# A two-layer graph attention kernel: layer 1's scaled rows on VectorE at the end of the mask stage, the skip rows one step later, layer 2's scale chain spread over two tiles

## The chip, the core and the metric

The kernel runs on one core of a Trainium2 chip. The metric is the device time of one execution in microseconds (us), median of three runs. One execution was also profiled; its rows are what this document reads. TensorE is called PE here as in the rows (PEld is its weight load), VectorE is DVE, ScalarE is ACT, GpSimd is POOL, and SP is the engine whose queue issues most DMAs.

## The reference

Two graph attention layers over 3125 nodes and 103125 edges (each node also has an edge to itself), with a residual and a layer norm behind them.

```python
def transformer_conv(x, src, dst, Wq, bq, Wk, bk, Wv, bv, Ws, bs, H, C, concat):
    q, k, v = ((x @ W + b).reshape(n, H, C) for W, b in ((Wq, bq), (Wk, bk), (Wv, bv)))
    alpha = einsum('ehc,ehc->eh', q[dst], k[src]) / sqrt(C)
    p = exp(alpha - segment_max(alpha, dst)[dst])
    out = segment_sum(p[:, :, None] * v[src], dst) / (segment_sum(p, dst) + 1e-16)
    out = out.reshape(n, H * C) if concat else out.mean(axis=1)
    return out + x @ Ws + bs
h = relu(transformer_conv(x, src, dst, ..., H=4, C=128, concat=True))
out = transformer_conv(h, src, dst, ..., H=2, C=128, concat=False)
return layernorm(x + out)
```

## The kernel before, in words

The edges become a dense matrix of 3125 x 3125 logarithms of edge counts (the mask), so that each layer is dense attention with the mask added to the scores. There are four stages, one after the other, each in a block of its own; a block ends when all engines and their waited DMAs have ended.

**The mask stage** (`mask_and_projections`) goes through 87 batches `b`. For each pair of batches DVE writes two one-hot tiles (`hots`, L799), PE multiplies them into counts (L978), ACT takes the logarithm (L563), and SP stores it to DRAM (L543). Between the batches PE and ACT also make layer 1's keys and values in 53 units (L941 to L958, L582, L584), from batch 13 on. A few batches carry other work on DVE: the edge lists (L777 to L788), the power-of-two scales of layer 1's weights, and at batches 13 and 14 a bound for the hidden rows: `h_row` (L832 to L838) and its inverse power of two `h_up` (L840). POOL then multiplies three tiles of 512 columns by `h_up` (L711): `v_back`, `Ws` and `bs` of layer 1. ACT waits for those three before the key units of heads 2 and 3, because `h_up` lies in the room of their keys. At the end DVE clears the first mask row in seven pieces (L867), and SP waits for its last stores (L549).

**Layer 1's attention** (`attention`) has 25 tiles `t` of 125 rows, each with 4 heads `h`, and each head has 7 steps `k`; every engine runs its own list in this order, and semaphores tie them. Per step PE computes the scores of a later piece (L1830), transposes part of the exponentials (steps 0 to 2, L1856), and sums values (L1871, L1873); at step 2 `values` waits until DVE has taken the head before out of PSUM (`s_sum`). DVE per step takes the head before out of PSUM at step 1 (`value_sum`, L1654 and L1656), adds the mask to a score piece and takes its maximum (L1616), splits a transposed piece (L1629), clears pieces of the next mask row (L1602, in heads 0 to 2 alone) and does one small step of the row weights. ACT does the exponentials in three parts (L1529) and casts; POOL makes the low halves of the weights (L1423) and finishes the rows (L1431 to L1438).

Once a tile, PE transposes the finished rows of the tile before into the bank `B_skip` (head 0, step 4, L1848), ACT and DVE read them (L1514, L1705), and PE then writes the skip product `x @ Ws` into the same bank at head 0, step 6 (L1837). DVE adds `bs` to it at the end of head 1, step 0 (L1776); POOL's row finish of head 0 waits for that.

In tile 1 DVE also runs `scale_step`: twelve dependent operations on 128 x 256 rows that give layer 2's weight scales, one per step in steps 0 to 6 of head 0 and 0 to 4 of head 1. POOL multiplies layer 2's weights by them in tiles 2 to 4, one weight a tile (`weights_scaled` at head 1, L1451; `weights_back` at head 2, L1457).

**Layer 2** has its projections (`projections2`) and the same `attention` with 2 heads.

Of the kernel before, what the change touches and what calls it, by code (L numbers as in the profile page):

```python
# [19 lines left out]
F32 = mybir.dt.float32  # L20
# [3 lines left out]
ALU = mybir.AluOpType  # L24
# [4 lines left out]
TP = 125  # L29
NT = N // TP  # L30
C = 128
H1, H2 = 4, 2
# [21 lines left out]
STEPS2 = 12  # L54
H_UP = 2.0 ** 3
SPLIT_TILE = 10
PRODUCTS = ((0, 0), (0, 1), (1, 0))
ROUND_UP = 1.03125
# [21 lines left out]
PAIRS = 2  # L80
LARGEST_AFTER, BOUNDS_AT, SCALE_AFTER, ROOT_AT, KV_FROM, CHECK_AFTER = 1, 2, 5, 6, 13, 31
HIDDEN_AT, SECOND_AT, ROW_AT = 13, 16, 8
SLOTS_AFTER, LISTS_AT = (11, 17, 23, 29), (13, 19, 25, 31)
# [233 lines left out]
def mask_and_projections(nc, x, src, dst, Wk, bk, Wv, bv, Wq, bq, Ws, bs,  # L317
# [3 lines left out]
    with ExitStack() as ctx:  # L321
# [3 lines left out]
        def sem(name):  # L325
            return ctx.enter_context(nc.semaphore(name))
# [16 lines left out]
        abs_bs, h_row = (k_room[:, 2 * N + i * H1 * C:2 * N + (i + 1) * H1 * C] for i in range(2, 4))  # L343
        h_up = abs_bs
        minus = sb("minus_ident", [C, C], F16)
# [37 lines left out]


        ends_i = hot[0:CP, 1, 0:4 * CG * CE].bitcast(I32).rearrange("p (a n) -> p a n", a=2)
        ends_f = ends_i.bitcast(F32)
# [13 lines left out]

        s_last = sem("chunk_ends_loaded")
        s_x, s_wk, s_bias, s_late = (sem(n) for n in ("x_loaded", "weights_loaded", "bias_loaded", "late_loaded"))
        s_ident0, s_ident, s_minus, s_const = (sem(n) for n in ("ident_zeroed", "ident_ready", "minus_ready", "const_ready"))
        s_dve = sem("dve_chain")
        s_xtp, s_xt = sem("xT_in_psum"), sem("xT_ready")
        s_below, s_chunkp, s_chunk = sem("chunks_below_ready"), sem("chunks_counted"), sem("first_chunk_ready")
        s_probe = [sem(f"probe{n}_loaded") for n in range(WG)]
        s_start = sem("start_ready")
        s_got = [[sem(f"window_{end}{n}_loaded") for n in range(WG)] for end in ("dst", "src")]
        s_list, s_lp = sem("edge_values_ready"), sem("edge_values_in_psum")  # L410
# [9 lines left out]
        s_abs_skip, s_skip_bound = sem("skip_weights_abs_ready"), sem("skip_bound_in_psum")  # L420
        s_h_scaled = sem("hidden_rows_scaled")
        s_h_row, s_h_colp, s_h_top = sem("hidden_bound_row_ready"), sem("hidden_bound_in_psum"), sem("hidden_bound_ready")
# [78 lines left out]
        with nc.Block() as block:  # L501
# [51 lines left out]
            def _(act):  # L553
# [12 lines left out]
                def unit(m, part):  # L566
# [9 lines left out]
                    if kind == "K":  # L576
                        h = t // NP
                        if h >= H1 - 2:
                            act.wait_ge(s_parts, 6)
                            act.wait_ge(s_h_scaled, 3)  # L580
                            act.wait_ge(s_h_colp, 1)
                        ins = act.activation(to[part], psum, ACT.Identity, bias=bk_sb[:, h:h + 1])  # L582
                    else:
                        ins = act.copy(to[part], psum)  # L584
# [57 lines left out]
            def _(pool):  # L642
# [65 lines left out]
                pool.wait_ge(s_parts, 6)  # L708
                pool.wait_ge(s_h_row, 4)
                for to, up in ((L["v_back"][:, :], h_up), (L["Ws"][:, 0, :], h_up), (L["bs"], h_up[0:TP, :])):  # L710
                    pool.tensor_tensor(to, to, up, ALU.mult).then_inc(s_h_scaled, 1)  # L711


                pool.wait_ge(s_parts, 6)
                pool.wait_ge(s_cnt, NBAT)
# [6 lines left out]
            def _(dve):  # L722
# [85 lines left out]
                for b in range(NBAT):  # L808
# [26 lines left out]
                    if b == HIDDEN_AT + 1:  # L835

                        dve.wait_ge(s_h_row, 2)
                        dve.tensor_scalar(h_row.bitcast(I32), h_row.bitcast(I32), EXPONENT, None, ALU.bitwise_and).then_inc(s_h_row, 1)  # L838
                        dve.wait_ge(s_h_row, 3)
                        dve.tensor_scalar(h_up.bitcast(I32), h_row.bitcast(I32), -1, INVERSE_UP, ALU.mult, ALU.add).then_inc(s_h_row, 1)  # L840
# [25 lines left out]
                for a, b in CUTS:  # L866
                    dve.scalar_tensor_tensor(first_mask[:, a:b], first_mask[:, a:b], STEEP, first_mask[:, a:b],  # L867
                                             ALU.mult, ALU.min).then_inc(s_cleared, 1)
                dve.wait_ge(s_cleared, NP)

                dve.wait_ge(s_many, 1)
# [340 lines left out]
def attention(nc, layer, H, KC, L, mask_dram, ident, s_seen, done=(), hT_dram=None, hT=None, second=None, bv2=None, xres=None, y=None, stats=None, out=None,  # L1212
# [6 lines left out]
    with ExitStack() as ctx:  # L1219
# [113 lines left out]
        with nc.Block() as block:  # L1333
# [73 lines left out]
            def _(pool):  # L1407
# [58 lines left out]
                def tile(t, i, parity):  # L1466
                    for h in range(H):
# [8 lines left out]
                        if exists(tn):  # L1476
                            low_parts(s + 1, hn)
                        if layer == 1 and h == 1 and 2 <= t <= 4:
                            weights_scaled((0, 2, 1)[t - 2])
                        if layer == 1 and h == 2 and 2 <= t <= 4:  # L1480
                            weights_back(t - 2, (0, 2, 1)[t - 2])
                        if layer == 2 and h == 1 and exists(t + 1):
# [112 lines left out]
            def _(dve):  # L1595
# [143 lines left out]
                def tile(t, i, parity):  # L1739
                    for h in range(H):  # L1740
                        s = t * H + h
                        for k in range(NP):
# [16 lines left out]
                            weights(s, h, k)  # L1759
                            if layer == 1 and t == 1 and h * NP + k < STEPS2:  # L1760
                                scale_step(h * NP + k)
                            if layer == 2:
# [5 lines left out]
                                for row in NORMS_AT.get((t, h, k), ()):  # L1768
                                    normed_rows(row)
                            if k == 0 and h == 1:  # L1770
                                dve.wait_ge(s_sp, t + 1)
# [37 lines left out]
            def _(pe):  # L1809
# [83 lines left out]
                def tile(t, i, parity):  # L1893
                    for h in range(H):
                        s = t * H + h
                        for k in range(NP):
# [15 lines left out]
                            if layer == 1 and k == 4 and h == 0 and not is_first(t):  # L1912
                                rows_transposed(t - 1)
                            if k == 6 and h == 0:
                                skip_product(t)
# [38 lines left out]
```

## Time and profile before

| what | value |
| --- | --- |
| median of 3 runs | 1842.06 us (1839.79 to 1844.08) |
| the profiled execution | 1843.3 us, of which its span is 1841.3 us |
| busy in the span | PE 1742.8 us (95%), DVE 1561.1 (85%), ACT 1262.7 (69%), POOL 1175.7 (64%) |
| mean granted clock of PE | 0.980 of full speed |
| mask stage | from 0 to about 229 us |
| layer 1's attention | from about 229 to about 1223 us |

The busy time of an engine is counted from its own rows; PE's matmuls overlap, so a small gap between two of them can be hidden in their modelled ends. For PE the distance from one start to the next is therefore read as well as the idle time that a row names.

### The profile page before, as it was taken

What the parts mean: (1) busy time and instruction counts of PE and PEld (TensorE: products, weight loads), DVE (VectorE), ACT (ScalarE), POOL (GpSimd) and SP (SyncE); (2) the same over time, 40 slices, a digit from 0 to 9 for tenths busy, and PEclk for the clock granted to TensorE, in tenths of its full rate; (3) what the DMA queues carried; (4) which work ended last, traced back from release to release, by engine and by line L of the source; (5) the groups of instructions that cost most, each with busy time, mean ns of one, the idle gap of its engine ahead of it and who ended that gap; (6) DMA issues with size and microseconds to landing.
All of it is one profiled execution on the core that took longest, in us unless ns stands there. A gap on an engine that the chain in (4) does not pass through costs nothing. (4 is left out here: it accounts for less than half of the span.)

```text
span 1841.3 us, 45045 instructions
## 1 busy us (share of the span) xinstructions
PE 1742.8 (95%) x15000; PEld 1301.7 (71%) x15000; DVE 1561.1 (85%) x4538; ACT 1262.7 (69%) x2093; POOL 1175.7 (64%) x1464
## 2 busy tenths in 40 slices
PE   3779899999999999999999999989899999999997
PEld 2556567777777777777777777756677777677776
DVE  7999889888888888888888888835798898989896
ACT  4479877777777777777777777732467676667675
POOL 4300056887777776777777777733477777767776
PEclk9799999999999999999999999989899999999999
DMA  6768857776787777778777787582499999989996
GB/s 165 220 189 255 241 129 152 152 155 153 150 163 155 161 153 150 154 159 159 160 153 150 160 158 158 122 233 60 98 172 183 181 180 169 173 175 188 173 184 110
DMA packets 753665, 301.76 MB, mean 164 GB/s; under 512 B 655864, under 2 KB 734076, under 8 KB 750185
## 3 DMA queue, kind: packets, MB, share of 16 engines
q1 hardware_dynamic: 752266, 296.96, 76.9%
q8 instruction: 124, 2.03, 0.5%
q0 software_dynamic: 640, 1.63, 0.3%
q14 instruction: 107, 0.87, 0.2%
q10 hardware_dynamic: 528, 0.26, 0.0%
HBM read 93.63 MB, written 47.83 MB: 77 GB/s over the span
## 5 line engine op out<-in xcount | busy, mean ns | idle before, releaser
L1423 POOL TENSOR_TENSOR prob_parts_l<-prob_l,prob_parts_l 125x512 f16<-125x512 f32 x600 | 720.6, 1232 | 13.4 <-ACT prob_parts_l L1538 13.4
L1529 ACT ACTIVATE prob_l<-prob_l,neg_max_l 125x1024 f32<-125x1024 f32 (+1 forms) x450 | 521.0, 1160 | 6.4 <-DVE neg_max_l L1624 6.1
L1830 PE MATMUL score_l<-room,QT_l 128*128 128x512 f16 (+2 forms) x2100 | 512.2, 353 | 1.4 <-DVE scale_rows L1796 1.2
L1544 ACT CAST probT_l<-transposed_l 128x375 f16<-128x375 f32 x450 | 213.0, 473 | 412.1 <-PE transposed_l L1856 412.1
L1871 PE MATMUL output_l<-V,prob_flipped_l 128*128 128x256 f16 x2400 | 459.9, 273 | 4.1 <-DMA prob_flipped_l<-prob_parts_l 4.1
L1873 PE MATMUL output_l<-V,prob_flipped_l 128*128 128x128 f16 x2400 | 427.9, 219 | 0.0
L1616 DVE CUSTOM_DVE_ANT_0 prob_l<-score_l,mask_even 125x512 f32<-125x512 f32 (+2 forms) x546 | 333.2, 614 | 87.1 <-PE score_l L1830 84.9
L1616 DVE CUSTOM_DVE_ANT_0 prob_l<-score_l,mask_odd 125x512 f32<-125x512 f32 (+2 forms) x504 | 308.2, 613 | 80.9 <-PE score_l L1830 78.7
L1538 ACT CAST prob_parts_l<-prob_l 125x1024 f16<-125x1024 f32 x300 | 309.2, 1032 | 0.1
L1871 PE MATMUL output_l<-V,probT_l 128*128 128x256 f16 x1350 | 272.8, 274 | 3.8 <-DVE probT_l L1629 1.9
L1871 PEld LDWEIGHTS output_l<-V,prob_flipped_l 128*128 128x128 f16 x2400 | 233.8, 97 | 55.5 <-issue 5.4
L1629 DVE TENSOR_TENSOR probT_l<-transposed_l,probT_l 128x375 f16<-128x375 f32 x450 | 244.6, 544 | 22.4 <-ACT probT_l L1544 14.7
L1830 PE MATMUL score_l<-KT,QT_l 128*128 128x512 f16 (+2 forms) x1050 | 257.4, 356 | 3.0 <-DVE piece_max_l L1616 3.0
L1873 PEld LDWEIGHTS output_l<-V,prob_flipped_l 128*128 128x128 f16 x2400 | 234.5, 98 | 28.4
L1830 PEld LDWEIGHTS score_l<-room,QT_l 128*128 128x128 f16 x2100 | 187.3, 98 | 91.3 <-issue 17.3
L1873 PE MATMUL output_l<-V,probT_l 128*128 128x128 f16 x1350 | 247.7, 219 | 0.0
L1411 POOL CAST QT_l<-q_now_l 128x125 f16<-128x125 f32 x150 | 43.6, 290 | 297.1 <-ACT q_now_l L1503 297.1
L1856 PE MATMUL transposed_l<-ident,prob_l 125*128 125x125 f32 (+1 forms) x1350 | 219.8, 271 | 7.4 <-ACT prob_l L1529 6.2
L1856 PEld LDWEIGHTS transposed_l<-ident,prob_l 125*128 125x128 f32 (+1 forms) x1350 | 172.1, 140 | 57.1 <-ACT prob_l L1529 4.0
L1871 PEld LDWEIGHTS output_l<-V,probT_l 128*128 128x128 f16 x1350 | 131.4, 97 | 81.4 <-DVE probT_l L1629 36.4
L1602 DVE SCALAR_TENSOR_TENSOR mask_even<-mask_even 125x512 f32<-125x512 f32 (+2 forms) x168 | 151.1, 899 | 0.0
L1873 PEld LDWEIGHTS output_l<-V,probT_l 128*128 128x128 f16 x1350 | 132.1, 98 | 24.0 <-issue 0.3
(217 smaller groups left out, 2388.4 us busy)
## 6 DMA issues: line engine op xcount, KB each, us to landing
mask_scratch<-log SPq DMA_DIRECT2D x87, 420.0 KB
mask_even<-mask_scratch SPq DMA_DIRECT2D x25, 448.0 KB
mask_odd<-mask_scratch SPq DMA_DIRECT2D x24, 448.0 KB
mask_odd<-mask_scratch SPq DMA_DIRECT2D x12, 896.0 KB
mask_even<-mask_scratch SPq DMA_DIRECT2D x12, 896.0 KB
prob_flipped_l<-prob_parts_l SPq DMA_TRANSPOSE x600, 3.1
hT_scratch<-rowsT_l SPq DMA_DIRECT2D x24, 250.0 KB, 3.5
mask_odd<-mask_scratch SPq DMA_DIRECT2D x12, 471.2 KB
```

Of the source, the lines that this page charges most:

```text
L1411: pool.tensor_copy(QT[:, u, 0, 0:TP], q_now[:, u, :]).then_inc(s_qh, 1)
L1423: pool.tensor_tensor(parts[0:TP, 1, a:b], prob[:, h % 2, a:b], parts[0:TP, 0, a:b], ALU.subtract).then_inc(s_flo, 1)
L1529: act.activation(e, e, ACT.Exp, bias=neg_max[:, h % 2:h % 2 + 1], accum_out=total[:, h % 2, c:c + 1]).then_inc(s_exp, 1)
L1538: act.copy(parts[0:TP, 0, a:b], prob[:, h % 2, a:b]).then_inc(s_fhi, 1)
L1544: act.copy(probT[:, q, 0, 0:n, 0:TP], flipped_in_psum(h, q, n)).then_inc(s_hi, 1)
L1602: dve.scalar_tensor_tensor(piece, piece, STEEP, piece, ALU.mult, ALU.min).then_inc(s_cleared, 1)
L1616: dve.tensor_tensor_reduce(out=prob[:, h % 2, a:b], in0=score_bank(h, p)[0:TP, 0:b - a], in1=mask[parity][:, a:b], scale=1.0, scalar=-3.0e ...
L1629: dve.tensor_tensor(probT[:, q, 1, 0:n, 0:TP], flipped_in_psum(h, q, n), probT[:, q, 0, 0:n, 0:TP], ALU.subtract).then_inc(s_t, 1)
L1830: last = pe.matmul(score_bank(h, p)[:, 0:b - a], QT[:, h % 2, i, :], KT[:, h, j, a:b], start=n == 0, stop=n == len(PRODUCTS) - 1)
L1856: last = pe.transpose(flip_bank(h, q)[0:w, i * TP:(i + 1) * TP], prob[:, h % 2, b * C:b * C + w], ident[0:TP, 0:TP])
L1871: pe.matmul(O[:, 0:2 * C], hi, V[:, b, h, :, :].rearrange("p a c -> p (a c)"), start=start, stop=False, skip_group_check=True)
L1873: return pe.matmul(O[:, 0:C], lo, V[:, b, h, 0, :], start=False, stop=stop, skip_group_check=True)
```

## The change

In the mask stage `h_up` moves into a part of the edge lists' tile (`rel`) that is free from batch 44 on, and is computed there instead of at batch 14. The three multiplications by it leave POOL and stand on DVE behind the clearing of the first mask row. ACT's key units of heads 2 and 3 wait for `h_up` itself (`s_h_row` at 4) instead of the products.

In layer 1 the skip product moves from head 0, step 6 to head 1, step 0 on PE, and its addition from head 1, step 0 to head 1, step 1 on DVE. Layer 2 keeps its places.

The twelve scale steps move from tile 1's heads 0 and 1 to head 3: steps 0 to 5 in tile 1, the other six in tile 2. POOL's multiplications of layer 2's weights move one tile later, to tiles 3 to 5.

```diff
+SKIP_AT, SKIP_ADDED = {1: (1, 0), 2: (0, 6)}, {1: 1, 2: 0}
+H_UP_AT = 44
...
-        h_up = abs_bs
...
+        rel_left = [rel[:, kind, :, :].rearrange("e n two -> e (n two)").bitcast(F32) for kind in range(2)]
+        h_up = rel_left[0][:, 0:H1 * C]
...
-                            act.wait_ge(s_h_scaled, 3)
+                            act.wait_ge(s_h_row, 4)
...
-                pool.wait_ge(s_parts, 6)
-                pool.wait_ge(s_h_row, 4)
-                for to, up in ((L["v_back"][:, :], h_up), (L["Ws"][:, 0, :], h_up), (L["bs"], h_up[0:TP, :])):
-                    pool.tensor_tensor(to, to, up, ALU.mult).then_inc(s_h_scaled, 1)
...
+                    if b == H_UP_AT:
+                        dve.wait_ge(s_hot, b // PAIR * 2)
                         dve.wait_ge(s_h_row, 3)
                         dve.tensor_scalar(h_up.bitcast(I32), h_row.bitcast(I32), -1, INVERSE_UP, ALU.mult, ALU.add).then_inc(s_h_row, 1)
...
                 dve.wait_ge(s_cleared, NP)
+                dve.wait_ge(s_h_row, 4)
+                for to, up_to in ((L["Ws"][:, 0, :], h_up), (L["v_back"][:, :], h_up), (L["bs"], h_up[0:TP, :])):
+                    ins = dve.tensor_tensor(to, to, up_to, ALU.mult)
+                link(ins)
...
-                        if layer == 1 and h == 1 and 2 <= t <= 4:
-                            weights_scaled((0, 2, 1)[t - 2])
-                        if layer == 1 and h == 2 and 2 <= t <= 4:
-                            weights_back(t - 2, (0, 2, 1)[t - 2])
+                        if layer == 1 and h == 1 and 3 <= t <= 5:
+                            weights_scaled((0, 2, 1)[t - 3])
+                        if layer == 1 and h == 2 and 3 <= t <= 5:
+                            weights_back(t - 3, (0, 2, 1)[t - 3])
...
-                            if layer == 1 and t == 1 and h * NP + k < STEPS2:
-                                scale_step(h * NP + k)
+                            if layer == 1 and h == 3 and 1 <= t <= 2 and k < STEPS2 // 2:
+                                scale_step((t - 1) * STEPS2 // 2 + k)
...
-                            if k == 0 and h == 1:
+                            if h == 1 and k == SKIP_ADDED[layer]:
                                 dve.wait_ge(s_sp, t + 1)
...
-                            if k == 6 and h == 0:
+                            if (h, k) == SKIP_AT[layer]:
                                 skip_product(t)
```

## Rows read from the trace of the kernel before

**Rows 1.** Waits of all engines: waiter, releaser, us in total, times, longest.

```profile
DVE prob_l L1616 <- PE score_l L1830: 163.6, 238, 2.3
...
PE mask_banks L978 <- DVE hot L799: 36.3, 20, 7.0
...
DVE rel L788 <- ACT rel L557: 2.3, 2, 1.9
```

**Rows 2.** Timeline of POOL, 62 to 100 us: start, duration, instruction, idle before.

```profile
74.32 2.37 POOL L711 TENSOR_TENSOR v_back<-v_back,room 128x512 f32<-128x512 f32 x1 [11.82 <-DVE room L840]
...
79.62 1.13 POOL L711 TENSOR_TENSOR bias_room<-bias_room,room 125x512 f32<-125x512 f32 x1
```

**Rows 3.** Timeline of DVE, 62 to 110 us.

```profile
75.66 3.05 DVE L799 TENSOR_TENSOR hot<-col_iota,rel 128x3840 bf16<-128x3840 f16 x1
78.63 1.18 DVE L777 TENSOR_SCALAR V<-V 128x256 f32<-128x256 int32 x1
79.84 1.06 DVE L778 TENSOR_SCALAR V<-V 128x256 f32<-128x256 f32 x1
...
83.64 2.15 DVE L799 TENSOR_TENSOR hot<-col_iota,rel 128x3840 bf16<-128x3840 f16 x1
...
96.04 0.29 DVE L778 TENSOR_SCALAR V<-V 128x256 f32<-128x256 f32 x1
```

**Rows 4.** Timeline of DVE, 0 to 62 us: a multiplication of the moved ones' shape.

```profile
49.26 0.69 DVE L295 TENSOR_TENSOR Wv_sb<-Wv_sb,room 128x512 f32<-128x512 f32 x1
```

**Rows 5.** Timeline of DVE, 195 to 245 us: the first operation of layer 1's attention.

```profile
228.94 0.07 DVE L1778 MEMSET QT_l<- 128x12 f16 x1 [5.18 <-PEq L501]
```

**Rows 6.** Waits of SP's queue, 0 to 240 us.

```profile
SPq L549 <- DMA mask_scratch<-log: 3.6, 1, 3.6
```

**Rows 7.** Timeline of PE, 600 to 642 us: heads 0 to 3 of tile 9.

```profile
607.33 1.10 PE L1837 MATMUL skip_rows_l<-Ws_sb,xT 128*125 128x512 f32 x2
608.27 0.66 PE L1830 MATMUL score_l<-room,QT_l 128*128 128x384 f16 x3
608.76 0.48 PE L1856 MATMUL transposed_l<-ident,prob_l 125*128 125x125 f32 x3
...
611.11 0.48 PE L1856 MATMUL transposed_l<-ident,prob_l 125*128 125x125 f32 x3
611.60 0.27 PE L1871 MATMUL output_l<-V,probT_l 128*128 128x256 f16 x1
...
618.28 0.48 PE L1856 MATMUL transposed_l<-ident,prob_l 125*128 125x125 f32 x3
...
629.98 0.48 PE L1856 MATMUL transposed_l<-ident,prob_l 125*128 125x125 f32 x3
630.30 0.27 PE L1871 MATMUL output_l<-V,probT_l 128*128 128x256 f16 x1
```

**Rows 8.** Timeline of DVE, 600 to 642 us, the same tile.

```profile
610.25 0.68 DVE L1776 TENSOR_TENSOR skip_l<-skip_rows_l,bias_room 125x512 f32<-125x512 f32 x1
...
611.16 0.29 DVE L1656 TENSOR_TENSOR summed_l<-output_l,summed_l 125x128 f32<-125x128 f32 x1
...
629.79 0.29 DVE L1656 TENSOR_TENSOR summed_l<-output_l,summed_l 125x128 f32<-125x128 f32 x1
```

**Rows 9.** Timeline of ACT, 600 to 625 us: ends of the third exponentials.

```profile
607.36 0.19 ACT L1529 ACTIVATION_READ_ACCUMULATOR prob_l<-prob_l,neg_max_l 125x1 f32 x1
...
617.77 0.19 ACT L1529 ACTIVATION_READ_ACCUMULATOR prob_l<-prob_l,neg_max_l 125x1 f32 x1
```

**Rows 10.** Timeline of PE, 293 to 301 us: tile 1, head 1.

```profile
297.14 0.54 PE L1856 MATMUL transposed_l<-ident,prob_l 125*128 125x125 f32 x3 [0.73 <-DVE probT_l L1629]
298.55 0.27 PE L1871 MATMUL output_l<-V,probT_l 128*128 128x256 f16 x1 [0.87 <-DVE summed_l L1656]
```

**Rows 11.** Timeline of DVE, 281 to 320 us: scale steps in tile 1.

```profile
284.62 0.49 DVE L1659 TENSOR_SCALAR scale_rows<-scale_rows 128x256 int32<-128x256 int32 x1
...
293.73 1.25 DVE L1682 TENSOR_SCALAR scale_rows<-scale_rows 128x256 int32<-128x256 int32 x1
```

More of the change, by code:

```diff
@@ L401, in mask_and_projections @@
         s_last = sem("chunk_ends_loaded")
+        s_probe = [sem(f"probe{n}_loaded") for n in range(WG)]
+        s_got = [[sem(f"window_{end}{n}_loaded") for n in range(WG)] for end in ("dst", "src")]
         s_x, s_wk, s_bias, s_late = (sem(n) for n in ("x_loaded", "weights_loaded", "bias_loaded", "late_loaded"))
@@ L406, in mask_and_projections @@
         s_below, s_chunkp, s_chunk = sem("chunks_below_ready"), sem("chunks_counted"), sem("first_chunk_ready")
-        s_probe = [sem(f"probe{n}_loaded") for n in range(WG)]
         s_start = sem("start_ready")
-        s_got = [[sem(f"window_{end}{n}_loaded") for n in range(WG)] for end in ("dst", "src")]
         s_list, s_lp = sem("edge_values_ready"), sem("edge_values_in_psum")
@@ L420, in mask_and_projections @@
         s_abs_skip, s_skip_bound = sem("skip_weights_abs_ready"), sem("skip_bound_in_psum")
-        s_h_scaled = sem("hidden_rows_scaled")
         s_h_row, s_h_colp, s_h_top = sem("hidden_bound_row_ready"), sem("hidden_bound_in_psum"), sem("hidden_bound_ready")
```

## The prediction

> **What bounds the kernel now.** I read the waits of all engines first. In the attention DVE waits 163.6 us for PE's scores, and PE waits for DVE in very few rows [rows 1]: PE sets the pace there, so an edit counts only where it takes away or adds a gap on PE. In the mask stage it is the other way round: PE waits 36.3 us in 20 gaps for DVE's one-hot tiles, while DVE's own waits for ACT come to 2.3 us [rows 1]. There DVE sets the pace, and any delay of a DVE operation moves the stage's end.
>
> Then I read the timelines at the three places that the diff touches, and PE's whole timeline from start to start, since its modelled ends cover small gaps. From 244 to 1223 us nearly every group of matmuls begins at the same distance behind its forerunner in all tiles. Three exceptions matter here. At head 1, step 2 the value sums begin 0.49 us behind the transposes (611.11 to 611.60), in other heads 0.32 (629.98 to 630.30) [rows 7]; that gap of 0.17 us stands in 24 of the 25 tiles. In the remaining one, tile 1, the same head has two long gaps [rows 10]. And there are some scattered waits for transposing DMAs, which the change does not touch.
>
> **Part A, the mask stage.** POOL's three multiplications run from 74.32 to 80.75 us [rows 2]. Three DVE operations in that stretch are long: 3.05 us where the same one takes 2.15 later; 1.18 and 1.06 where one of that shape takes 0.29 [rows 3]. That is 0.90 + 0.89 + 0.77 = 2.56 us of delay on the engine that sets the pace, and it goes with POOL's multiplications. What is late next? DVE's only waits behind this place are the two for ACT's list (2.3 us) [rows 1], and ACT's list is made from PE's transposes, which stand in PE's order behind counts that waited for DVE. So the chain moves as a whole, and I take 2.5. Bounds: 0, if those waits swallow it, and 2.56.
>
> SBUF — State Buffer in the Trainium skill (section "SBUF: two separate sides") says that VectorE and GpSimd share one pair of ports as a lock: whoever begins first holds it for a whole instruction, and the other stands still. The trace agrees in kind. By the rule each of three multiplications could hold DVE for its full length; taken as 1.13 us, that of the shortest [rows 2], this would be an estimate of 3.4 us in place of 2.56. The measured delay decides.
>
> What is added: three multiplications on DVE behind its last clearing. The nearest row, same shape and operands, has 0.69 us [rows 4], so 2.07 us together. Their cover is the stage's end: DVE idles 5.18 us before the next stage's first operation [rows 5], because SP still waits 3.6 us for its last store [rows 6]. I cost them at nothing; without that cover they would cost 2.07. Behind them DVE only reads one flag. `h_up` itself is one operation in either place: nothing. Its new wait is for one-hot tiles that DVE finished a pair of batches before: nothing. ACT's wait sits before the unit of batch 47, behind that batch's logarithm, which needs tiles that DVE issues behind `h_up` at batch 44, so it is over when ACT comes to it. POOL's next work waits for the last counts as before.
>
> **Part B, the skip rows.** The 0.17 us is DVE's doing: it adds the skip rows (610.25, 0.68 us) in front of the value sum, which therefore ends at 611.45 [rows 8], and PE begins 0.15 us later [rows 7]. Behind the change the addition stands after the value sum, which ends sooner by about the addition's 0.68 us. That is more than 0.17, so the gap goes whole: 24 x 0.17 = 4.1 us. The addition now delays the score piece and the split of step 2 behind it, but these were behind it before as well. POOL's add that needs the skip rows is its third operation after the value sum, so it gives up the time that it gained. No DMA moves.
>
> The product moves over one score piece and one set of transposes, so these come 608.27 - 607.33 = 0.94 us sooner on PE [rows 7]. The transposes need ACT's third exponential, whose accumulator is read by 607.55 [rows 9], 1.21 us before they begin at 608.76; 0.27 remain. In head 1 to 2 the same hand-over has 618.28 - 617.96 = 0.32 us [rows 7, 9] and no gap, since those transposes begin 0.49 behind the scores as everywhere. If 0.32 were the least that it takes, 25 x 0.05 = 1.25 us would be lost. I take nothing, and keep 4.1 and 2.9 as bounds. The product's own wait, for DVE's reading of the bank, has more time than before: nothing.
>
> **Part C, the scale chain.** Tile 1's head 1 loses 0.73 + 0.87 = 1.60 us by the marked idle time [rows 10], plus about 0.16 at each that the marks leave out, as the unmarked gap of part B shows: 1.9 us. DVE comes late there since the steps stand beside clearings and skip rows; one of them took 1.25 us [rows 11]. Head 3 has no clearings, and DVE waits there for scores. But the first step now stands right in front of head 3's value sum, which ends at 630.08 for a start of PE at 630.30 [rows 7, 8]: 0.22 us, of which the hand-over takes 0.15. Only 0.07 is free. A step at that place in head 0 took 0.49 us [rows 11]; so some 0.4 us is lost once in tile 1 and once in tile 2, 0.8 in all. Later steps of the head fall into DVE's waits. Net -1.1. Bounds: -1.9, if the first steps hide; and with 1.25 us at both places 2 x 1.18 = 2.4 lost, so +0.5. POOL's weight multiplications run a tile later, same number and places: nothing, though the waits for transposing DMAs behind them can fall differently by about 1 us.
>
> **The sum.** -2.5 - 4.1 - 1.1 = -7.7 us. From the profiled 1843.3 us this gives 1835.6. That execution lay 1.2 above the median of the runs shown, 1842.06, so the median comes to 1834.4; I say 1834.5.
>
> **The rivals.** (1) The mask stage's gain is swallowed: PE and ACT have lists of their own, and ACT's log of the last batches ends close to the stage's end. For it: the two waits for ACT. Against: PE's 20 gaps for DVE's tiles. Then -5.2: 1836.9 us. (2) The gap moves: the transposes of head 1 now wait for the exponential, by as much as 0.17 a tile, and part B gives nothing. For it: only 0.27 us remain. Against: 0.32 shows no gap. Then -3.6: 1838.5 us. (3) The first scale step of head 3 is held by POOL's low halves, both times for 1.25 us. For it: the long step of tile 1. Against: the step of 0.49 at the like place. Then -6.1: 1836.0 us. SBUF — State Buffer in the Trainium skill (same section) states such a lock; by it the first steps would wait for the end of a POOL operation. (4) Slower: the wait of rival 2 grows. A gap of y in each of 25 tiles gives -7.7 + 25y; it decides for slower from y = 0.46 on, and y = 0.5 gives 1846.9 us. Against: the exponential is done before the transposes even at the new place, and ACT's work before it is unchanged. (5) The change does nothing, since both engines' lists find another wait of equal length at each place: 1842 us.
>
> **Chances.** My forecast 0.60, with a range of its own from 1832 to 1836.5; rival 1 0.13, rival 2 0.14, rival 3 0.08, rival 4 0.02, rival 5 0.03. About 0.2% (3.7 us, so 1838.4) is what a measurement here can tell from no change; the runs of before lie 2 us to either side of their median. Half of rival 2 falls below 1838.4, and the scatter takes some 0.06 from the cases near it: faster 0.82, same 0.15, slower 0.03. For 8 in 10 the range reaches up over rival 2, to 1839, and down from the full bounds (2.56 + 4.1 + 1.9 = 8.6, so 1833.5) by the scatter and the DMA waits of about 1 us, to 1830.
>
> **What would show it.** Right: around 75 us DVE's one-hot tiles keep 2.1 us and the stage's end comes about 2.5 us sooner, with three DVE multiplications of about 0.7 us before an idle stretch that remains; head 1's value sums begin 0.32 behind the transposes in all tiles; tile 1's two gaps are gone, with one of about 0.4 in head 3 of tiles 1 and 2. Wrong: the next stage begins as late as before (A); the transposes of head 1 begin more than 0.49 behind their scores (B); gaps of 1 us in head 3 (C).

## The result, and the profile after

The changed kernel takes 1829.87 us (median of 4 runs, 1829.15 to 1831.58) against 1841.17 for the kernel before (4 runs); ratio 0.9938, 95% interval 0.9925 to 0.9951. That is 11.3 us less (9.0 to 13.8 by the interval), where the prediction had 7.7, and 0.13 us below the low end of its range. The profiled execution took 1829.15, its span 1827.3 us. In the profile all three parts show what was said of them; the sum was too small.

**Mask stage.** The timeline of VectorE (DVE) after, 74 to 92 us (start, duration, engine, line, instruction, idle before it), answers to [rows 3]:

```profile
75.31 2.15 DVE L797 TENSOR_TENSOR hot<-col_iota,rel 128x3840 bf16<-128x3840 f16 x1
77.38 0.28 DVE L775 TENSOR_SCALAR V<-V 128x256 f32<-128x256 int32 x1
77.70 0.29 DVE L776 TENSOR_SCALAR V<-V 128x256 f32<-128x256 f32 x1
...
86.92 0.69 DVE L786 TENSOR_SCALAR rel<-mask_banks 128x512 f16<-128x512 f32 x1 [0.26 <-ACT rel L561]
```

The three long instructions have their own length again: 3.05, 1.18 and 1.06 became 2.15, 0.28 and 0.29. The last row was not foreseen: the wait for ACT's list, up to 1.9 in [rows 1], is 0.26. The stage's end, from the same engine's timeline at 195 to 245 us: first the clearings of the kernel before, then the changed kernel, then SP's wait in it:

```profile
219.95 3.81 DVE L867 SCALAR_TENSOR_TENSOR mask_even<-mask_even 125x512 f32<-125x512 f32 x7
```

```profile
215.73 3.81 DVE L867 SCALAR_TENSOR_TENSOR mask_even<-mask_even 125x512 f32<-125x512 f32 x7
219.57 0.69 DVE L874 TENSOR_TENSOR Ws_sb<-Ws_sb,rel 128x512 f32<-128x512 f32 x1
220.18 0.68 DVE L874 TENSOR_TENSOR v_back<-v_back,rel 128x512 f32<-128x512 f32 x1
220.78 0.69 DVE L874 TENSOR_TENSOR bias_room<-bias_room,rel 125x512 f32<-125x512 f32 x1
225.51 0.07 DVE L1784 MEMSET QT_l<- 128x12 f16 x1 [4.04 <-PEq L505]
```

```profile
SPq L553 <- DMA mask_scratch<-log: 4.5, 1, 4.5
```

The clearings begin 4.2 us sooner than before, the three added multiplications take 0.69, 0.68, 0.69, and 4.04 us of idle time remain behind them, [rows 5] with 5.18. Of the 4.2 us, 3.4 arrive at the attention's start (228.94 to 225.51); SP now waits 4.5 instead of 3.6 for the last store [rows 6].

**Skip rows.** TensorE's (PE's) timeline after, 600 to 606 us, heads 0 and 1 of tile 9, answers to [rows 7], and below it DVE's, which answers to [rows 8]:

```profile
600.96 0.65 PE L1836 MATMUL score_l<-room,QT_l 128*128 128x384 f16 x3
601.45 0.48 PE L1862 MATMUL transposed_l<-ident,prob_l 125*128 125x125 f32 x3
...
602.43 1.07 PE L1843 MATMUL skip_rows_l<-Ws_sb,xT 128*125 128x512 f32 x2
603.34 0.56 PE L1836 MATMUL score_l<-room,QT_l 128*128 128x309 f16 x3
...
604.72 0.48 PE L1862 MATMUL transposed_l<-ident,prob_l 125*128 125x125 f32 x3
605.04 0.28 PE L1877 MATMUL output_l<-V,probT_l 128*128 128x256 f16 x1
```

```profile
603.89 0.29 DVE L1662 TENSOR_TENSOR summed_l<-output_l,summed_l 125x128 f32<-125x128 f32 x1
...
605.40 0.68 DVE L1782 TENSOR_TENSOR skip_l<-skip_rows_l,bias_room 125x512 f32<-125x512 f32 x1
```

The values begin 0.32 behind the transposes, not 0.49: the gap is gone, and the addition stands 1.5 us behind the value sum. Head 1's first transposes, which the skip product no longer precedes, still begin 0.49 behind their scores (600.96 to 601.45), so they don't wait for the exponential. The skip product is followed by the next scores after 0.91 (602.43 to 603.34), at its old place after 0.94 [rows 7]. From tile 6 on a tile takes 38.71 us where it took 38.92.

**Scale chain.** Tile 1's gaps [rows 10] are gone. The first scale step in head 3 of tile 1, on DVE, and the gap that it makes on PE (312.76 to 313.26 is 0.50, elsewhere 0.32):

```profile
312.27 0.31 DVE L1665 TENSOR_SCALAR scale_rows<-scale_rows 128x256 int32<-128x256 int32 x1
312.50 0.28 DVE L1660 COPY summed_l<-output_l 125x128 f32<-125x128 f32 x1
```

```profile
312.76 0.48 PE L1862 MATMUL transposed_l<-ident,prob_l 125*128 125x125 f32 x3
313.26 0.27 PE L1877 MATMUL output_l<-V,probT_l 128*128 128x256 f16 x1
```

So the loss is 0.18, once in tile 1 and once in tile 2 (352.16), not 0.4.

### The profile page after: what moved, and what is told of

Same layout as the page of the kernel before. It is cut to its first block and busy times, and to the rows that moved or that the text cites. A ratio compares the mean times of both kernels' runs of the same rounds, so it can differ in the third digit from the quotient of the medians.

```text
span 1827.3 us, 45046 instructions
## 1 busy us (share of the span) xinstructions
PE 1732.7 (95%) x15000; PEld 1301.8 (71%) x15000; DVE 1555.2 (85%) x4541; ACT 1259.5 (69%) x2093; POOL 1169.5 (64%) x1461
```

## The experiments

Twelve experiments ran, each beside runs of the kernel before on the same chip. The profiles are compared by one event of every tile, the first transposition of its finished rows (L1848 in the kernel before, L1854 after it). This table is worked out from PE's timelines of all kernels: when the attention's first query product starts, when the rows of tile 0 are transposed, and how long it is from that event of one tile to that of another (`0 to 1`, `2 to 6`, `6 to 23`). Each row is one execution.

```
kernel (profile)             first query  tile 0   0 to 1   2 to 6   6 to 23
before                          228.91    289.51   40.80   157.41   662.98
before again                    228.32    288.93   40.81   157.47   661.68
mask part alone                 226.74    287.67   41.08   157.38   662.54
skip part alone                 229.70    290.28   41.09   155.40   658.05
scale part alone                229.85    290.94   39.11   158.59   661.83
scale part guarded              228.98    289.35   39.10   158.20   662.41
skip addition alone             228.83    288.30   41.14   156.29   658.91
products on GpSimd, late        225.65    286.35   41.06   156.56   662.34
products on VectorE, early      227.88    288.84   40.75   157.18   662.59
changed                         225.47    287.43   38.89   155.42   658.05
changed again                   226.62    287.23   38.90   155.61   658.06
changed, without scale part     227.03    287.29   41.15   155.64   658.16
steps one later                 226.71    287.53   38.71   155.97   658.05
bias parts off GpSimd           225.09    287.16   38.71   155.98   658.20
```

**Each part alone, and the kernel before again.** The mask part is the diff's lines on `h_up`, on the three products and on the waits that they need, at its core

```
- pool.wait_ge(s_h_row, 4)
- for to, up in ((L["v_back"][:, :], h_up), (L["Ws"][:, 0, :], h_up), (L["bs"], h_up[0:TP, :])):
-     pool.tensor_tensor(to, to, up, ALU.mult).then_inc(s_h_scaled, 1)
...
+ dve.wait_ge(s_h_row, 4)
+ for to, up_to in ((L["Ws"][:, 0, :], h_up), (L["v_back"][:, :], h_up), (L["bs"], h_up[0:TP, :])):
+     ins = dve.tensor_tensor(to, to, up_to, ALU.mult)
+ link(ins)
```

the skip part

```
+ SKIP_AT, SKIP_ADDED = {1: (1, 0), 2: (0, 6)}, {1: 1, 2: 0}
...
- if k == 0 and h == 1:
+ if h == 1 and k == SKIP_ADDED[layer]:
...
- if k == 6 and h == 0:
+ if (h, k) == SKIP_AT[layer]:
```

and the scale part

```
- if layer == 1 and h == 1 and 2 <= t <= 4:
-     weights_scaled((0, 2, 1)[t - 2])
+ if layer == 1 and h == 1 and 3 <= t <= 5:
+     weights_scaled((0, 2, 1)[t - 3])
...
- if layer == 1 and t == 1 and h * NP + k < STEPS2:
-     scale_step(h * NP + k)
+ if layer == 1 and h == 3 and 1 <= t <= 2 and k < STEPS2 // 2:
+     scale_step((t - 1) * STEPS2 // 2 + k)
```

> Part A alone (the mask stage's edits; the skip rows and the scale chain stay as before). My theory: what GpSimd's three multiplications took from VectorE goes (2.6 us), and with it a stretch of TensorE at half clock behind them (about 1.6 us of VectorE's wait for ScalarE's list); the next stage begins some 3.4 us sooner, and the time falls by 2 to 3.5 us. Rival: the gain is swallowed before the stage's end, then the time stays within 1 us of before. Second rival: the clock has no part in it, then the stage ends 2.5 us sooner and VectorE still waits 1.9 us for the list.

Measured: 1837.98 us, ratio 0.9973 (0.9963 to 0.9983): 3.8 us less by the medians, 3.1 to 6.8 by the interval. The profile fits the second rival better than the theory: VectorE still waits 1.56 us for the list, and the first query comes 2.2 us sooner than in the first profile of before, not 3.4. But that profile is of the slowest of the nine runs, 1840.51 us.

> Part B alone (skip product and its addition one step later in layer 1). My theory: each tile is 0.21 us shorter, 0.17 from the gap ahead of head 1's value sums and 0.04 from the product standing between other matmuls; 24 tiles give 5.0 us, and tile 1 keeps a part of its two gaps. Rival: only the gap counts, 4.1 us. Second rival: the transposes of head 1 wait for the exponential, then under 1 us.

Measured: 1834.58 us, ratio 0.9960 (0.9946 to 0.9974): 7.2 us less by the medians, 4.8 to 9.9 by the interval. A tile is 0.21 shorter, as the theory says; the time fell by more than the 5.0 that this gives.

> Part C alone (scale steps in head 3 of tiles 1 and 2, weight multiplications a tile later). My theory: tile 1's head 1 loses only the usual 0.17 us, so 1.8 us are won, and head 3 of tiles 1 and 2 loses about 0.18 each: 1.5 us less in all, plus or minus 1 us for the scattered waits on transposing DMAs. Rival: the first step costs what the prediction said, 0.4 each, then 1.1. Second rival: the weight multiplications' tiles lose as much as tile 1 won, then nothing.

Measured: 1841.03 us, ratio 0.9998 (0.9989 to 1.0007). The second rival came true.

> The kernel before, profiled once more. My theory: the gap of 0.17 us in head 1 and the two gaps of tile 1 recur to the hundredth, while the waits for transposing DMAs (0.9 us in tile 3, 0.6 in tile 4, 1.3 in tile 10, 1.2 in layer 2) fall elsewhere or in other sizes, so that a part of the difference between two profiles is chance. Rival: they recur at the same places, and the change took them away.

Measured: 1839.29 us in one execution, span 1837.3. The gaps of part B and of tile 1 recur in it. TensorE's waits for flips (the DMAs that transpose parts of the exponentials, `prob_flipped_l` in the rows) in tiles 3 and 4 recur too; one in tile 10 (1.27 us more than usual from start to start) and one in layer 2 (1.17 us), which the first profile of the kernel before had, don't. The one in tile 10 is in no other profile; at the place of the one in layer 2 six other profiles have a wait of 0.52 to 0.85 us, and the rest at most 0.16.

Alone, the skip and the mask part each bring a gain. The scale part alone brings nothing that can be measured, though its tile 1 is 1.7 us shorter (40.80 to 39.11). Its profile shows where that goes. PE, DVE and GpSimd (POOL) in tile 5:

```profile
468.99 0.28 PE L1871 MATMUL output_l<-V,probT_l 128*128 128x256 f16 x1 [1.75 <-DVE probT_l L1629]
```

```profile
465.08 2.71 DVE L1602 SCALAR_TENSOR_TENSOR mask_even<-mask_even 125x384 f32<-125x384 f32 x1
...
470.19 0.55 DVE L1602 SCALAR_TENSOR_TENSOR mask_even<-mask_even 125x384 f32<-125x384 f32 x1
```

```profile
465.01 2.37 POOL L1451 TENSOR_TENSOR spare<-spare,scale_rows 128x1024 f32<-128x1024 f32 x1
```

POOL's weight multiplication began 0.07 us ahead of a clearing on DVE, and the clearing, 0.55 long elsewhere, ended 2.71 after its start, at 467.79, some 0.4 behind POOL's end at 467.38. In the changed kernel's profile the same two start the other way round, and TensorE doesn't wait:

```profile
460.12 0.55 DVE L1608 SCALAR_TENSOR_TENSOR mask_even<-mask_even 125x384 f32<-125x384 f32 x1
```

```profile
460.18 2.72 POOL L1457 TENSOR_TENSOR spare<-spare,scale_rows 128x1024 f32<-128x1024 f32 x1
```

**The scale part with that meeting made impossible.**

```
  if layer == 1 and h == 1 and 3 <= t <= 5:
+     pool.wait_ge(s_cleared, NP * (t + 1) + 5)
      weights_scaled((0, 2, 1)[t - 3])
```

> The scale part alone again, and GpSimd starts each weight multiplication of tiles 3 to 5 only after VectorE has cleared piece 4 of the next tile's mask. Theory (a clearing that starts while GpSimd multiplies waits for its end): in the scale part alone the multiplication began at 465.01 and the clearing of 384 columns at 465.08, took 2.71 instead of 0.55, and TensorE stood 1.75 at 468.99; with the guard that clearing takes 0.55 to 0.6 in all three tiles, the stand is gone, and the kernel is about 1.5 below the kernel before (1.9 won in tile 1, 0.4 lost in head 3). Rival (the stand is something else, such as a late exponential in tile 5): the stand stays, 1.7 us, and the time stays that of the scale part alone, within 0.5 of the kernel before.

Measured: 1841.57 us, ratio 1.0000 (0.9992 to 1.0009). The clearings take 0.58, 0.58 and 0.55 in the three tiles, and the gap at that place is gone, as the theory says. The time is not gained. Tile 5 loses as much at another place, to a flip that comes late, at the end of that tile:

```profile
486.21 0.27 PE L1872 MATMUL output_l<-V,prob_flipped_l 128*128 128x256 f16 x1 [1.69 <-DMA prob_flipped_l<-prob_parts_l]
```

So the meeting made TensorE stand in the one profile, and taking it away didn't make the kernel faster; how often other executions have it isn't shown. Tiles 3 to 6 together take 158.2 us here and 158.6 with the scale part alone, 157.4 and 157.5 before.

**The skip addition alone.** The product stays in head 0's last step.

```
- if k == 0 and h == 1:
+ if h == 1 and k == (1 if layer == 1 else 0):
```

> Only the addition of the skip rows is moved to the tile's second step; the product stays in head 0's seventh step. Theory (the 0.17 gap is the addition's, 0.04 a tile the product's place): a tile gets shorter by 0.17, not by 0.21, so 24 x 0.17 = 4.1 us, about 1837.7. Rival (both belong to the addition): 0.21 a tile, 5.0 us, 1836.8. Second rival (the addition waits for its product either way, and the gap stays): nothing.

Measured: 1836.63 us, ratio 0.9974 (0.9962 to 0.9986). A tile without a single wait takes 38.74 (rows' transpositions at 950.78 and 989.52) instead of 38.92. That is 0.18, and the product's new place gives the 0.03 that is left to 38.71. The time, 5.2 us less by the medians (2.6 to 7.0 by the interval), can't choose between the theory's 4.1 and the rival's 5.0. The second rival falls.

**Place or engine.** Two kernels take the mask part apart: the three products on POOL at the stage's end, and on DVE at the old place in batch 14.

```
  # late, on GpSimd
+ pool.wait_ge(s_h_row, 4)
+ for to, up_to in ((L["Ws"][:, 0, :], h_up), (L["v_back"][:, :], h_up), (L["bs"], h_up[0:TP, :])):
+     pool.tensor_tensor(to, to, up_to, ALU.mult).then_inc(s_h_scaled, 1)
...
  # early, on VectorE, in batch 14
+ dve.wait_ge(s_h_row, 4)
+ for to, up_to in ((L["v_back"][:, :], h_up), (L["Ws"][:, 0, :], h_up), (L["bs"], h_up[0:TP, :])):
+     dve.tensor_tensor(to, to, up_to, ALU.mult).then_inc(s_h_scaled, 1)
```

> The mask part with the engine left as it was: GpSimd does the three multiplications at the end of the mask stage. Theory (it is the place beside VectorE's rows that costs, not the engine): the last clearing starts as early as with the mask part alone, some 4 us sooner than in the kernel before, and the first query product comes about 2 to 3 us sooner; time as the mask part alone, 3 to 4 us below the kernel before. Rival (VectorE is the better engine at the end): GpSimd's three take 1.1 to 2.4 each, end after the 5 us that are free, and 1 us or more of the gain is lost.

Measured: 1838.48 us, ratio 0.9987 (0.9978 to 0.9996): 3.4 us less by the medians, 0.7 to 4.0 by the interval.

> The engine changed and the place left: VectorE does the three multiplications in batch 14, with the combined scale row still formed there. Theory (VectorE bounds the mask stage, so its own 3 x 0.69 = 2.07 replace the 2.56 that its instructions waited for GpSimd): about 0.5 us faster than the kernel before, plus what a TensorE that stays at full clock gives, up to 1.7. Rival (the change of the engine is what counts): as much as the mask part alone, 3 to 4 us. Second rival (nothing was lost to GpSimd, the delays were other waits): 2 us slower.

Measured: 1842.73 us, ratio 1.0004 (0.9995 to 1.0013).

The place decides. Late on POOL, the clearings start at 215.79, as early as with DVE's products (215.73), and the first query comes at 225.65. POOL's three rows:

```profile
218.28 2.44 POOL L717 TENSOR_TENSOR Ws_sb<-Ws_sb,rel 128x512 f32<-128x512 f32 x1 [155.61 <-PE mask_banks L985]
220.68 1.25 POOL L717 TENSOR_TENSOR v_back<-v_back,rel 128x512 f32<-128x512 f32 x1
221.90 1.25 POOL L717 TENSOR_TENSOR bias_room<-bias_room,rel 125x512 f32<-125x512 f32 x1
```

They end at 223.15, 2.5 us before the first query, so they are hidden. Only the first, which started inside DVE's clearings (they end at 219.60), took twice its time: here POOL waited for DVE. Early on DVE, the three take 0.69, 0.68 and 0.68 on the engine that sets the pace, in place of 2.56 of delays; the clearings start at 219.04, 0.9 and 0.5 sooner than in the two profiles of before (219.95, 219.57), where 2.56 - 2.07 = 0.5 was expected, and the time is the same within its interval.

**The changed kernel again, and without the scale part.** The second is the changed kernel with the scale part's lines put back as before.

> The changed kernel once more. Theory (what the first profile of it showed is the change, and not one execution): first query product 3 to 3.5 us sooner than in the kernel before; tile 6 on shorter by 0.21 a tile with the values right behind the transposes; no gaps of 0.9 and 1.1 in tile 1, two of 0.18 in head 3 of tiles 1 and 2; about 1830, 11 to 12 below the kernel before. Rival (the first profile had a luck that belongs to one execution: VectorE's list wait of 0.26 where the mask part alone had 1.56, few waits for flips): the list wait is 1.6 again and the waits for flips in tiles 3 and 5 are 1 us and more, and the time is 1832 to 1833.

Measured: 1830.91 us, ratio 0.9940 (0.9926 to 0.9954).

> The changed kernel with the scale part undone: all twelve steps in tile 1, the weight multiplications in tiles 2 to 4. Theory (beside the other two parts the scale part is worth what tile 1 loses, less the two short gaps: 0.9 + 1.1 - 0.4, and the tiles of the weight multiplications cost the same in both): 1.5 us slower than the changed kernel run beside it. Rival (what was measured of the scale part alone, nothing, holds here too, since GpSimd's weight multiplications cost more a tile later): the same within 0.5 us.

Measured: 1833.63 us, ratio 0.9958 (0.9945 to 0.9972).

Of the first of the two, the rival was half right. The list wait of 0.26 isn't in every execution: here it is 1.75, and the attention begins 1.15 later; but the long waits for flips and the time of 1832 to 1833 didn't come true. DVE's row, and a table of the windows (busy time and instructions of PE, weight loads, DVE, ACT and POOL; then PE's granted clock, DMA share, GB/s) of this profile and, second, of the first one of the same kernel:

```profile
88.95 0.69 DVE L786 TENSOR_SCALAR rel<-mask_banks 128x512 f16<-128x512 f32 x1 [1.75 <-ACT rel L561]
```

```profile
84.00:88.00 4.00, 4.00 (x20) 2.31 (x18) 3.20 (x2) 1.86 (x3) 0.00 (x0) 0.57 1.02 308
...
242.00:248.00 6.00, 5.48 (x41) 3.73 (x42) 4.24 (x15) 4.63 (x9) 2.30 (x3) 1.00 0.60 136
```

```profile
84.00:88.00 4.00, 4.00 (x31) 2.56 (x30) 3.74 (x4) 3.88 (x6) 0.00 (x0) 1.00 1.08 326
...
242.00:248.00 6.00, 6.00 (x35) 4.02 (x34) 4.46 (x15) 3.86 (x8) 0.83 (x1) 0.72 0.54 122
```

At 84 to 88 us the granted clock was 0.57 here (a mean, most of the stretch at 1.2 GHz, the lower of PE's two levels) and 1.00 there (2.4 GHz, the upper level); in both, PE had just waited 2.11 us for DVE's tiles. Two matmuls that took 1.06 there took 2.00 here, ACT's list came later, and DVE waited. And at 242 to 248 it is the other way round, 1.00 here and 0.72 there. By tile 0's rows the two executions stand at 287.23 and 287.43. What the clock gave in the mask stage was given back in tile 0, so it isn't part of the gain.

Without the scale part the kernel is 2.7 us slower by the medians and 2.3 by the time of tile 23's rows (1180.95 against 1178.70), so here the theory's 1.5 was too small and the rival falls. Tile 1 then loses more than before, 41.15 us against 40.80 though a usual tile is shorter:

```profile
294.93 0.54 PE L1862 MATMUL transposed_l<-ident,prob_l 125*128 125x125 f32 x3 [0.73 <-DVE probT_l L1635]
295.74 0.27 PE L1877 MATMUL output_l<-V,probT_l 128*128 128x256 f16 x1 [0.27 <-DVE summed_l L1662]
298.83 0.28 PE L1877 MATMUL output_l<-V,probT_l 128*128 128x256 f16 x1 [0.35 <-DVE probT_l L1635]
```

The third gap comes with the skip addition at its new place, among tile 1's scale steps: the skip part alone (41.09) and the addition alone (41.14) have it too.

**Scale steps one later.**

```
- if layer == 1 and h == 3 and 1 <= t <= 2 and k < STEPS2 // 2:
-     scale_step((t - 1) * STEPS2 // 2 + k)
+ if layer == 1 and h == 3 and 1 <= t <= 2 and 1 <= k <= STEPS2 // 2:
+     scale_step((t - 1) * STEPS2 // 2 + k - 1)
```

> The changed kernel with each scale step one step later in its tile, in the second to seventh step of head 3. Theory (the gap of 0.18 in head 3 of tiles 1 and 2 is the first scale step ahead of the value copy on VectorE): both gaps go, 0.36 us, which the profile can show and the time hardly. Rival (a step at the third step of head 3 stands in the way of something else): the gaps move and stay.

Measured: 1829.97 us, ratio 0.9936 (0.9922 to 0.9949). Both gaps are gone: tile 1 takes 38.71 instead of 38.90. In the time this can't be told from the changed kernel.

**A like delay elsewhere.** In the changed kernel POOL still splits layer 1's value bias at 51 to 62 us. This kernel has the steps one later and the split on ACT and DVE:

```
+ if b == PARTS_AT[0]:
+     act.copy(bias_high[0], bv_sb[0:96, :]).then_inc(s_part, 1)
...
+ if b == PARTS_AT[1]:
+     dve.tensor_tensor(bias_left, bv_sb[0:96, :], bias_high[0], ALU.subtract).then_inc(s_part, 1)
...
- pool.tensor_copy(bias_high[0], bias).then_inc(s_part, 1)
...
- pool.tensor_tensor(bias_parts[64:96, :], bias_left[64:96, :], bias_high[1][64:96, :], ALU.subtract).then_inc(s_parts, 1)
```

> The changed kernel with the steps one later, and with the split of layer 1's value bias taken off GpSimd: four copies on ScalarE and two subtractions on VectorE in batches 9 to 17, in place of six instructions on GpSimd at 51 to 62 us. Theory (a VectorE instruction that starts beside such GpSimd work waits for its end): the five lengthened VectorE instructions of that stretch, 2.56, 3.20, 2.56, 0.70 and 1.20, fall to 2.15, 1.65, 2.15, 0.28 and 0.29, 3.7 us; two subtractions of 0.4 to 0.7 are added; 2.4 to 3 us below the changed kernel. Rival (the mask stage is held by transfers and lists as much as by VectorE, or the clock turns): less than 1 us is left at the first query product. Second rival: ScalarE's copies make its lists late, and it is slower.

Measured: 1830.95 us, ratio 0.9935 (0.9921 to 0.9949). DVE in the changed kernel, 52 to 57 us, and then in this one:

```profile
52.75 2.56 DVE L797 TENSOR_TENSOR hot<-col_iota,rel 128x3840 bf16<-128x3840 f16 x1
55.24 3.20 DVE L797 TENSOR_TENSOR hot<-row_iota,rel 128x2880 bf16<-128x2880 f16 x1
```

```profile
53.48 2.15 DVE L800 TENSOR_TENSOR hot<-col_iota,rel 128x3840 bf16<-128x3840 f16 x1
55.55 1.65 DVE L800 TENSOR_TENSOR hot<-row_iota,rel 128x2880 bf16<-128x2880 f16 x1
```

The delays go as foreseen, the clearings start at 215.73 although the list wait is 1.70, 2.0 sooner than in the changed kernel's second profile (217.76) with its 1.75. The first query comes 1.5 sooner (225.09 against 226.62). Tile 0's rows stand at 287.16 against 287.23, and the time is the changed kernel's: all of it was given back in tile 0. The way from the first query to tile 0's rows took 62.07 us here and 60.61 there, and the granted clock at 242 to 248 us was 0.75 here and 1.00 there; that the clock is all of it isn't shown:

```profile
242.00:248.00 6.00, 6.00 (x37) 4.19 (x36) 4.50 (x16) 3.70 (x8) 0.40 (x1) 0.75 0.45 101
```

The second rival falls, the first holds in another form. No kernel here is measurably better than the changed one.

## Where the prediction was right, and which terms were mis-sized

**What bounds the kernel: right in the main.** The gaps that left PE in layer 1's tiles made those tiles shorter by as much, and the delays that left DVE brought the mask stage's end forward. Not all of it reaches the end of the kernel: the bias split's 1.5 us were gone by tile 0's rows, and most of tile 1's 1.7 us in the scale part alone by tile 6's. PE's waits for DVE's one-hot tiles stay, 35.1 us in 18 gaps after:

```profile
PE mask_banks L984 <- DVE hot L797: 35.1, 18, 7.0
```

**Part A, -2.5: near by the rows, too small by the times of the part alone.** The first profile suggested more (-3.4 at the first query), but that holds a clock of one execution. By tile 0's rows the six profiles of the table whose mask stage is the old one (before, before again, skip part, scale part, scale part guarded, skip addition) average 289.55; the five whose mask stage is the diff's (mask part, changed, changed again, changed without scale part, steps one later) average 287.43: -2.1 (0.1 of it is the skip edits' doing, which shorten tile 0 too and of which the second group has more). The times of the mask part alone say more, 3.8 us by the medians and at least 3.1 by the interval, above the prediction's upper bound of 2.56; its one profile is of its slowest run, and where the rest lies isn't shown. The price of the added multiplications, nothing, was right, and so was their 0.69.

The weighing against the Trainium skill (SBUF — State Buffer, section "SBUF: two separate sides") can be settled too. It calls the port pair an exclusive lock for the whole instruction. The rows agree: a DVE instruction that starts inside POOL's multiplication ends about its own length after POOL's end (75.66 + 3.05 = 78.71, POOL's first ends at 74.32 + 2.37 = 76.69 and the instruction takes 2.15; tile 5 of the scale part alone likewise), and in the late POOL products the lock is seen from the other side. The estimate of 3.4 was too high since DVE paid only about what was left of POOL's instruction when its own started: 1.03, 1.03 and 0.91 us were left, and the delays were 0.90, 0.89 and 0.77. The second of POOL's three, which [rows 2] leaves out, is

```profile
76.66 3.00 POOL L711 TENSOR_TENSOR Ws_sb<-Ws_sb,room 128x512 f32<-128x512 f32 x1
```

**Part B, -4.1: the term that was mis-sized.** The step that failed was "so the gap goes whole: 24 x 0.17 = 4.1 us", together with "the product moves" costed at nothing, and a lower bound of 2.9 but none above 4.1. Measured it is 38.92 - 38.71 = 0.21 a tile, so 24 x 0.21 = 5.0: the addition gives 0.18 of it, the product's new place 0.03. The fear behind the lower bound, and rivals 2 and 4, did not come true. On top, tiles 3 to 6 lose less to late flips. What the column 2 to 6 has beyond four usual tiles (4 x 38.92 = 155.7, or 4 x 38.71 = 154.8) is 0.6, 0.6, 0.8, 0.8, 1.1 and 1.1 us in the six profiles with both skip edits; without them, and with the weight multiplications in their old tiles, 1.7, 1.8, 1.7, 0.9 and 1.5. That is some 0.7 us on average. That it is the skip part's doing, and by which way, was not shown; the values of the two groups overlap.

**Part C, -1.1: mis-sized as well.** The step that failed was "some 0.4 us is lost once in tile 1 and once in tile 2": the first step took 0.31 there, not the 0.49 of [rows 11], and the loss was 0.18 each. And the gain in tile 1 was read from the kernel before alone: beside part B, tile 1 would have lost 41.15 - 38.71 = 2.4 us and not 1.9, since the moved addition meets the scale steps. So part C is worth -2.4 + 0.4 = -2.0 in company. Alone it is worth nothing that can be measured, and there "POOL's weight multiplications run a tile later: nothing" fails in both profiles: they met a clearing in one, a flip came late in the other, and tiles 3 to 6 took 1.2 and 0.8 us longer than before. In the two profiles of the changed kernel neither happened; why not isn't shown. Rival 3 fell.

**The sum.** -2.1 - 5.0 - 2.0 = -9.1, with the flips -9.8, inside the interval of 9.0 to 13.8 and 1.4 to 2.1 more than was forecast. The rest, up to the measured 11.3, can't be assigned: it is less than the interval's half width, and single executions differ by more. The stretch behind tile 23's rows, in which all kernels here run almost the same code, took from 647.4 to 651.7 us in the fourteen profiles. Seen from the forecast, the 4.6 us between 1834.5 and 1829.87 are 0.9 of part B, 0.9 of part C, 0.7 of flips, less 0.4 for part A, 0.9 from the starting point (the kernel before took 1842.06 in the three runs shown first and 1841.17 in four), and some 1.6 that stay open. The low end of the range, 1830, came from bounds of 4.1 and 1.9 for parts B and C that both lay below what was measured, 5.0 and 2.0.

The times of the runs don't give the same split. Mask, skip and scale part alone took off 3.8, 7.2 and 0.8 us by the medians, the first two together (the changed kernel without the scale part) 7.4 (5.2 to 10.1 by the interval). So alone the mask and the skip part each gave more than was forecast and more than their rows explain, and together less than the sum of the two. What lies behind that isn't shown; with one or two profiles of each kernel the rows can't tell it from chance. Two profiles set side by side would have misled here, since the first of before and the first of after differ by 14.0 us in their spans.

## What to carry to other kernels

Work on GpSimd can lengthen VectorE's instructions without a wait in the profile: here three multiplications cost VectorE 2.56 us, about what was left of each when VectorE's instruction started. Look for instructions longer than their like, and move the work to a stretch where VectorE stands, whichever engine then does it. Parts of a change that share an engine's queue need not be additive: cost each beside the others, as the moved addition among the scale steps shows. A gain that the clock makes at one place is to be followed to the next stage before it is counted. A term that is costed at nothing needs a bound on both sides, as the moved product and the tiles of the weight multiplications show.

## What the runs showed of the hardware

In two profiles a start 0.06 us ahead of POOL's multiplication or 0.07 us behind it went with a clearing of 0.55 or 2.71 us. The granted clock of the same kernel at the same place, behind a wait of the same 2.11 us, was 1.00 in one execution and 0.57 in the next. In three profiles the first query came before 225.7 us; in two of them the clock in tile 0 at 242 to 248 was then 0.72 and 0.75, in the third (late products on GpSimd) 1.00, and this one alone kept its gain up to tile 0's rows (286.35). What decides between these isn't shown.
